# Causal attention beside top-2 experts: one bank for the attention's outputs and one for side products, the last two value products and the expert biases at the end, and a memory set behind each scatter of results

## The chip, the cores and the metric

One Trainium2 chip, one NeuronCore. The metric is the device time of one launch in microseconds; the median of three runs is given, and one more execution was profiled.

## What is computed

The input x is 2 x 1024 rows of 128 numbers (float32), that is 16 tiles of 128 rows, 8 in each batch. Cut to what matters:

```
xn  = layernorm(x)
# attention, one head of 128, causal, within each batch of 1024 rows
q, k, v = xn Wq^T + bq, xn Wk^T + bk, xn Wv^T + bv
a   = softmax(mask(q k^T / sqrt(128))) v
# experts: 16, hidden width 512, each row goes to the 2 with the highest router probability
p   = softmax(xn Wr + br);  gate = the 2 largest p of a row, 0 elsewhere
y_e = relu(xn W1[e] + b1[e]) W2[e] + b2[e]
out = x + a + sum_e gate_e y_e
```

## The kernel before

The program is written by hand for each engine; order and semaphores stand in the code, so each engine does its own list from top to bottom and waits where the list says so.

**Start (to about 31 us).** x is loaded and normalised, transposed to `xT`, the router's logits are made, q, k (transposed, `qT`, `kT`) and `v` projected. VectorE chooses two experts for each row (`choose`) and works out the row's place in a region of DRAM that belongs to the expert (`rank`). GpSimd scatters each tile's normalised rows to these places, 2 x 16 indirect DMAs (L413), each followed by a memory set of 128x512 on a scratch tile `tick` and a wait for it (L415).

**Attention (about 31 to 92 us).** A loop over t = 0..15, one tile of 128 query rows in each step, with i = t mod 8, so tile t looks at i+1 tiles of keys. TensorE's list for step t (`attend_after`, L1069) is: `probs_transposes(t+1)` (L1016, into `pT`), `scores(t+3)` (L1003, into `pS[t%2]`), `carry(t)`, and `attend(t)` (L1047, probabilities times `v`, into PSUM bank `pO[t%2]`). `carry(t)` slips small products into the other bank `pO[(t+1)%2]`: the last ranks at t=0, sums of squares of the expert weights at t=1, 3, 6, 10 (`weight_sums`, L992, 4 experts each), rows of the tile table (L960), hidden biases (L968), the transposes of the dense gate table at t=7 (`dense_transposes`, L975), the products gate x b2 at t=9, 11, 12, 14 (`bias_products`, L982, 128x512 each; bv is one more row of it) and scale factors at t=13 (L987). The bank that `carry` uses must first be empty, so it waits for `o_read`, and the next `attend` into that bank waits until VectorE has read the side product. ScalarE does the exponentials (`softmax`, L513), the copy of the first four transposed tiles (`probsT_copy`, L522), squares and scaled copies of the expert weights (`squares`, `high`). VectorE does `row_max(t+2)` (L742), `inverse_sum(t)`, its part of the copy (L752), `attended(t-1)` (L761: bank times 1/sum plus `xin`, then `o_read`), and one extra a step (router bookkeeping, `scales`, `add_bias` L705, `low` L736). `attended(15)` ends the stage.

**Experts (about 92 to 177 us).** SyncE waits for all scatters of rows (L345) and reads the sorted rows back as 47 tiles of 128 slots (L347), in 7 chunks (`XG`). For tile j TensorE does `hidden(j)` (12 matmuls in float16 parts, L1136 to L1138), `result(j-2)` (L1148, into `pO[j%2]`) and `slot_transpose(j+2)` (L1104). VectorE does `slot_parts(j+2)` (L816, L817), `y_of(j-2)` (L824) into one of six buffers `ybuf`, and `low(e)` for the experts that are left. ScalarE does the ReLUs (L551), `high`, and from tile 16 on 24 diagonal gate matrices `diag`. GpSimd waits for `y_done` and scatters the 128 results to `pairs_dram` (L421), one 512-byte row for each (row, choice). `pairs_dram` is laid out tile, partition, choice.

**End (about 177 to 197 us).** TensorE does 22 matmuls that nobody reads (`KEEP`, L1172). SyncE waits for all scatters of results (L350) and loads `pairs` in 8 DMAs of 2 tiles (L352). `xin` gets the weighted pairs: for tiles 0 to 11 by TensorE (`diag` times pairs, L1180, three groups of 4 tiles, each added by one VectorE instruction `add_sums`, L856), for tiles 12 to 15 by VectorE (`combine`, L846). Five DMAs write `out` (L356), each when its tiles are done (L355).

Of the kernel before, what the change touches and what calls it, by code (L numbers as in the profile page):

```python
# [6 lines left out]
ALU = mybir.AluOpType  # L7
# [8 lines left out]
P = 128  # L16
# [3 lines left out]
def attention_and_top2_experts(nc, x, Wk, bk, Wq, bq, Wv, bv, Wr, br, W1, b1, W2, b2, out):  # L20
# [27 lines left out]
    NSUM = 3  # L48
    KEEP = 22
# [10 lines left out]
    with ExitStack() as ctx:  # L60
# [217 lines left out]
        pairs_v = pairs_dram.rearrange("(t p k) d -> p t k d", p=P, k=K)  # L278
# [14 lines left out]
        SUMS = {1: 0, 3: 1, 6: 2, 10: 3}  # L293
        BIAS = {9: 0, 11: 1, 12: 2, 14: 3}
        HIGH = {4: (0,), 6: (1,), 8: (2,), 10: (3,), 12: (4,), 13: (5,)}
        LOW = {5: (0,), 7: (1,), 9: (2,), 11: (3,), 13: (4,), 14: (5,)}

        HIGH_LATE = {j: (j + 6,) for j in range(E - 6)}
        LOW_LATE = {j: (j + 5,) for j in range(1, E - 5)}

        @block.sync
        def _(sp):
# [54 lines left out]
            sp.wait_ge(out_sent, 16 * 5)  # L357

        @block.gpsimd
        def _(pool):  # L360
# [14 lines left out]
            pool.iota(rows_i[:, :, D:D + 1], pattern=[[K * P, NT], [0, 1]], base=0, channel_multiplier=K)  # L375
# [41 lines left out]
            for j in range(TILES):  # L417
                if j in XG:
# [4 lines left out]
                                        oob_is_err=False).then_inc(y_sent[j % NYB], 16)  # L423

        @block.scalar
        def _(act):
# [72 lines left out]
            def denseT_copy():  # L499
                act.wait_ge(denseT_done, 1)  # L500
                nc.scalar.copy(denseT[:, :], pO[0][:, :]).then_inc(denseT_copied, 1)

            def high(e):
                act.wait_ge(scale_done, e // WG + 1)
                nc.scalar.activation(w1hi[:, e, :], w1[:, e, :], ACT.Copy,
                                     scale=wscale[:, e:e + 1]).then_inc(whi_done, 1)
# [17 lines left out]
            def attention(a, z):  # L524
                softmax(a)
                softmax(a + 1)
                probsT_copy(a)
                for t in range(a, z):
                    if t + 1 < z:
                        probsT_copy(t + 1)  # L530
                    if t + 2 < z:
                        softmax(t + 2)
                    for e in SQUARES.get(t, ()):
                        squares(e)
                    for e in HIGH.get(t, ()):
                        high(e)
                    if t == 2:
                        exponentials()
                    if t == 7:
                        denseT_copy()  # L540

            attention(0, NT)

            act.wait_ge(cf_done, 1)
            for j in range(TILES):
# [9 lines left out]
                if E <= j < E + K * NSUM * G:  # L555
                    k, t = (j - E) % K, (j - E) // K
                    nc.scalar.activation(diag[k][:, t, :], ident[:, :], ACT.Copy,
                                         scale=gate[:, k, t:t + 1]).then_inc(diag_done, 1)

        @block.vector  # L560
        def _(dve):
# [122 lines left out]
            def bias_table():  # L684
                dve.wait_ge(b1_made, 1)
                dve.tensor_copy(b1raw[:, :, :], pO[0][:, 0:NCH * TILE_COLS].rearrange("p (c j) -> p c j", c=NCH)
# [13 lines left out]
            def add_bias(t, g, bank):  # L700
# [3 lines left out]
                dve.wait_ge(o_read, t)  # L704
                dve.tensor_tensor(xin[:, here, :], bank[:, :].rearrange("p (t d) -> p t d", t=G), xin[:, here, :],  # L705
                                  ALU.add).then_inc(b2_added, 1)
                dve.wait_ge(b2_added, g + 1)
# [7 lines left out]
            def factor_tables():  # L715
# [3 lines left out]
                                  pO[0][:, None, 0:TILE_COLS].broadcast_to([P, NCH, TILE_COLS]), ALU.mult)  # L719
                dve.tensor_scalar(cf[:, :].bitcast(I32), pO[0][:, 0:TILE_COLS].bitcast(I32), -1.0, float(254 << 23),  # L720
                                  ALU.mult, ALU.add).then_inc(cf_done, 1)

            def scales(g, bank):
                s = slice(WG * g, WG * g + WG)
# [8 lines left out]
            def low(e):  # L733
                dve.wait_ge(whi_done, e + 1)
                dve.wait_ge(scale_done, e // WG + 1)
# [22 lines left out]
            def attended(t):  # L758
                dve.wait_ge(rinv_done, t + 1)
                dve.wait_ge(o_done, t + 1)  # L760
                dve.scalar_tensor_tensor(out=xin[:, t, :], in0=pO[t % 2][:, 0:D], scalar=rinv[:, t:t + 1],  # L761
                                         in1=xin[:, t, :], op0=ALU.mult, op1=ALU.add).then_inc(o_read, 1)

            def attention(a, z):
                row_max(a)
                row_max(a + 1)
                probsT_copy(a)
                for t in range(a, z):
                    if t + 2 < z:
                        row_max(t + 2)  # L770
                    inverse_sum(t)
                    if t + 1 < z:
                        probsT_copy(t + 1)
                    if t > a:
                        attended(t - 1)
                    if t == 0:
                        rank(NG - 1)
                    if t == 1:
                        tiles_of_experts()
                    if t == 2:  # L780
                        experts_of_tiles()
                    if t == 3:
                        first_rows()
                    if t == 4:
                        rows_of_tiles()
                    if t == 5:
                        bias_table()
                    if t == 6:
                        gates()
                    if t == 12:  # L790
                        dve.wait_ge(scale_done, NW)
                        factors()
                    if t == 13:
                        factor_tables()
                    if t in SUMS:
                        scales(SUMS[t], pO[(t + 1) % 2])
                    if t in BIAS:
                        add_bias(t, BIAS[t], pO[(t + 1) % 2])
# [406 lines left out]
```

## Time and profile before

| | us |
|---|---|
| median of 3 runs (lowest, highest) | 197.53 (197.06, 200.04) |
| the profiled execution, its own time | 199.13 |
| its span, first to last instruction | 197.4 |
| mean granted TensorE clock, share of full | 0.965 |

Times in the rows are microseconds from the start of the span, of the one profiled execution. Engines: PE is TensorE's matmuls and PEld its weight loads, DVE VectorE, ACT ScalarE, POOL GpSimd, SP SyncE, SPq and POOLq DMA issue. The ends of matmuls are modelled. "L1148" is a line of the kernel. A float32 matmul is two records (x2 for one product), so `attend` on n key tiles is x2n.

### The profile page before, as it was taken

What the parts mean: (1) busy time and instruction counts of PE and PEld (TensorE: products, weight loads), DVE (VectorE), ACT (ScalarE), POOL (GpSimd) and SP (SyncE); (2) the same over time, 40 slices, a digit from 0 to 9 for tenths busy, and PEclk for the clock granted to TensorE, in tenths of its full rate; (3) what the DMA queues carried; (4) which work ended last, traced back from release to release, by engine and by line L of the source; (5) the groups of instructions that cost most, each with busy time, mean ns of one, the idle gap of its engine ahead of it and who ended that gap; (6) DMA issues with size and microseconds to landing.
All of it is one profiled execution on the core that took longest, in us unless ns stands there. A gap on an engine that the chain in (4) does not pass through costs nothing.

```text
span 197.4 us, 4998 instructions
## 1 busy us (share of the span) xinstructions
PE 174.0 (88%) x1528; PEld 153.0 (77%) x1528; DVE 114.5 (58%) x445; ACT 117.5 (60%) x347; POOL 104.3 (53%) x150
## 2 busy tenths in 40 slices
PE   6999967978886999878999999999999899888583
PEld 6977544646866665567999999999999899888582
DVE  2868782998576387756898854445554455320061
ACT  3686986485443753620999768876987785620000
POOL 7735888888888880000055555555555455463000
PEclk9999997999998899999999999999999999999759
DMA  5899994111451112555435001000100100000973
GB/s 138 201 356 405 406 407 184 42 42 44 127 147 52 40 31 59 117 121 110 98 88 129 30 24 43 30 10 30 42 30 27 39 17 34 27 17 4 285 242 106
DMA packets 23441, 21.62 MB, mean 110 GB/s; under 512 B 3589, under 2 KB 18259, under 8 KB 23416
## 3 DMA queue, kind: packets, MB, share of 16 engines
q1 hardware_dynamic: 20888, 17.06, 28.6%
q0 software_dynamic: 2528, 4.24, 6.2%
q8 instruction: 13, 0.21, 0.5%
q14 instruction: 12, 0.10, 0.2%
HBM read 14.94 MB, written 7.32 MB: 113 GB/s over the span
## 4 chain that ended last, share of the span: by engine, by line
PE 68%; DVE 15%; issue 6%; DMA 4%; ACT 3%; another core or an unknown queue 1%; POOL 1%; SPq 1%; POOLq 0%; DVEq 0%
PE pO L1148 21%; PE pO L1047 6%; PE pS L1136 6%; PE pS L1138 5%; PE pS L1137 5%; PE pS L871 4%; PE pS L1003 3%; PE pS L1180 3%; PE pS L914 3%; DMA slots<-pairs_dram 3%; PE pT L1104 2%; PE pO L982 2%; DVE pS L742 2%; PE pT L1016 2%; DVE xin L761 2%
## 5 line engine op out<-in xcount | busy, mean ns | idle before, releaser
L421 POOL DMA_INDIRECT pairs_dram<-ybuf,pair x47 | 46.3, 984 | 59.5 <-DVE ybuf L824 47.7
L551 ACT ACTIVATE xT<-pS,b1t 128x128 f32<-128x128 f32 x188 | 55.0, 411 | 23.6 <-PE pS L1138 22.9
L1148 PE MATMUL pO<-w,xT 128*128 x376 | 52.0, 282 | 0.7 <-DVE ybuf L824 0.7
L1148 PEld LDWEIGHTS pO<-w,xT 128*128 128x128 f32 x376 | 45.6, 192 | 0.9 <-ACT xT L551 0.9
L413 POOL DMA_INDIRECT slots_dram<-rows,slotrow x32 | 31.4, 983 | 13.5 <-POOL tick L415 8.6
L1136 PE MATMUL pS<-xT,w1hi 128*128 128x128 f16 x188 | 34.0, 219 | 2.3 <-DVE xT L817 1.4
L1138 PE MATMUL pS<-xT,w 128*128 128x128 f16 x188 | 33.9, 219 | 0.0
L1137 PE MATMUL pS<-xT,w1hi 128*128 128x128 f16 x188 | 33.9, 219 | 0.0
L816 DVE CAST xT<-pT 128x128 f16<-128x128 f32 x47 | 13.7, 291 | 31.3 <-PE pT L1104 28.0
L1136 PEld LDWEIGHTS pS<-xT,w1hi 128*128 x188 | 21.3, 113 | 3.6 <-DVE xT L817 2.0
L1047 PEld LDWEIGHTS pO<-v,probsT 128*128 128x128 f32 x144 | 18.8, 202 | 3.5 <-issue 2.9
L1137 PEld LDWEIGHTS pS<-xT,w1hi 128*128 x188 | 21.4, 114 | 0.0
L1138 PEld LDWEIGHTS pS<-xT,w 128*128 x188 | 21.3, 113 | 0.0
L1047 PE MATMUL pO<-v,probsT 128*128 128x128 f32 x144 | 20.4, 291 | 0.4 <-DVE wscale L730 0.4
L1003 PE MATMUL pS<-kT,qT 128*128 128x512 f32 (+3 forms) x48 | 19.8, 524 | 0.5 <-ACT v L489 0.5
L824 DVE TENSOR_SCALAR ybuf<-pO,cf 128x128 f32<-128x128 f32 x47 | 16.1, 342 | 4.1 <-PE pO L1148 4.1
L522 ACT COPY probsT<-pT 128x512 f32<-128x512 f32 (+3 forms) x16 | 8.1, 505 | 16.6 <-PE pT L1016 10.8
L415 POOL MEMSET tick<- 128x512 f32 x32 | 17.3, 540 | 0.0
L513 ACT ACTIVATE probs<-pS,negm 128x128 f32<-128x128 f32 (+7 forms) x16 | 11.9, 743 | 8.5 <-DVE negm L742 8.2
L742 DVE CUSTOM_DVE_ANT_0 pS<-pS,causal 128x128 f32<-128x128 f32 (+7 forms) x16 | 12.6, 793 | 3.6 <-PE pS L1003 3.5
L817 DVE TENSOR_TENSOR xT<-pT,xT 128x128 f16<-128x128 f32 x47 | 13.7, 292 | 1.6
L1016 PE MATMUL pT<-ident,probs 128*128 128x128 f32 x72 | 11.2, 284 | 3.0 <-ACT probs L513 3.0
(158 smaller groups left out, 278.0 us busy)
## 6 DMA issues: line engine op xcount, KB each, us to landing
w<-in_L_ffn_W SPq DMA_DIRECT2D x8, 1024.0 KB, 8.3
slots<-slots_dram SPq DMA_DIRECT2D x47, 65.0 KB, 1.9
slots<-pairs_dram SPq DMA_DIRECT2D x8, 256.0 KB, 5.4
slots_dram<-slots SPq DMA_DIRECT2D x16, 65.0 KB
xin<-in_L_attn_x SPq DMA_DIRECT2D x4, 256.0 KB, 3.5
out<-xin SPq DMA_DIRECT2D x3, 256.0 KB, 2.3
pairs_dram<-ybuf,pair POOLq DMA_INDIRECT x47
slots_dram<-rows,slotrow POOLq DMA_INDIRECT x32
```

The costliest lines, as they stand in the source:

```text
L413: pool.indirect_dma_start(slots_dram, bass.IndirectOffsetOnAxis(ap=slotrow[:, k, t:t + 1], axis=0), rows_i[:, t, :], None).then_inc(rows_s ...
L415: step(pool.memset(tick[:, :], 0.0))
L421: pool.indirect_dma_start(pairs_dram, bass.IndirectOffsetOnAxis(ap=pair[:, j:j + 1], axis=0), ybuf[:, j % NYB, :], None, bounds_check=NT * ...
L551: ins = nc.scalar.activation(hid[:, j % NHB, here], pA(j)[:, here], ACT.Relu, bias=b1t[:, c, j:j + 1])
L742: dve.tensor_tensor_reduce(out=pS[t % 2][:, 0:n], in0=pS[t % 2][:, 0:n], in1=causal[:, S - n:], scale=-SCALE, scalar=HUGE, op0=ALU.add, op ...
L824: dve.tensor_scalar(ybuf[:, j % NYB, :], pO[j % 2][:, 0:D], cf[:, j:j + 1], None, ALU.mult).then_inc(y_done, 1)
L1003: ins = pe.matmul(pS[t % 2][:, a:z], qT[:, t * P:(t + 1) * P], kT[:, at + a:at + z], start=True, stop=True)
L1047: ins = pe.matmul(pO[t % 2][:, 0:D], probsT[t % 2][:, j // G, j % G * P:(j % G + 1) * P], v[:, t // TB * TB + j, :], start=(j == 0), stop= ...
L1136: pe.matmul(to, w_hi, x_hi, start=True, stop=False)
L1137: pe.matmul(to, w_hi, x_lo, start=False, stop=False)
L1138: ins = pe.matmul(to, w_lo, x_hi, start=False, stop=True)
L1148: ins = pe.matmul(pO[r % 2][:, 0:D], hid[:, r % NHB, c * P:(c + 1) * P], second_weights(r, c), start=(c == 0), stop=(c == NCH - 1))
```

## The change

1. Attention: all value products go to `pO[0]`, all side products to `pO[1]` (`bank_of`); `attend(t)` waits for `o_read >= t`. The lists are reordered: VectorE does `inverse_sum(t-1)`, `attended(t-1)`, its part of the copy, `row_max(t+3)` and then the extra; ScalarE does `softmax(t+2)` ahead of `probsT_copy(t+1)`.
2. `weight_sums` and `scales` run twice, on 8 experts each (SG), in place of four times on 4. `high` and `low` are put at other steps; 4 experts' `low` run in the attention in place of 6, 12 among the expert tiles in place of 10, two tiles nearer to their use.
3. The last two value products (t = 14, 15), `dense_transposes` and the four `bias_products` move behind the last expert tile, with `attended(14)`, `attended(15)` and the four `add_bias`. The 22 matmuls of `KEEP` are taken out.
4. The sums of pairs by TensorE are cut as 4, 4, 2, 2 tiles; six output DMAs in place of five.
5. `pairs_dram` is laid out partition, tile, choice: what a partition reads of two tiles is one run of 2 KB, before two runs of 1 KB; its rows for one tile are 16 KB apart, before 1 KB.
6. GpSimd does a memory set of 128x384 on `tick`, and waits for it, behind each indirect DMA of results.

```diff
-    NSUM = 3
-    KEEP = 22
+    SUM_TILES = [(0, 4), (4, 8), (8, 10), (10, 12)]
+    NDIAG = SUM_TILES[-1][1]
+    LAST = 2
+    SG = 8
...
-        pairs_v = pairs_dram.rearrange("(t p k) d -> p t k d", p=P, k=K)
+        pairs_v = pairs_dram.rearrange("(p t k) d -> p t k d", t=NT, k=K)
...
-        SUMS = {1: 0, 3: 1, 6: 2, 10: 3}
-        BIAS = {9: 0, 11: 1, 12: 2, 14: 3}
-        HIGH = {4: (0,), 6: (1,), 8: (2,), 10: (3,), 12: (4,), 13: (5,)}
-        LOW = {5: (0,), 7: (1,), 9: (2,), 11: (3,), 13: (4,), 14: (5,)}
+        SUMS = {2: 0, 10: 1}
+        HIGH = {4: (0,), 5: (1,), 6: (2,), 7: (3,), 11: (4,), 12: (5,)}
+        LOW = {6: (0,), 11: (1,), 12: (2,), 13: (3,)}
-        LOW_LATE = {j: (j + 5,) for j in range(1, E - 5)}
+        LOW_LATE = {j: (j + 3,) for j in range(1, E - 3)}
+        def bank_of(t):
+            return pO[0] if t < NT - LAST else pO[(TILES - NT + t) % 2]
...
-            for n, (a, z) in enumerate(((12, 14), (0, 4), (14, 16), (4, 8), (8, 12))):
+            for n, (a, z) in enumerate(((12, 14), (0, 4), (14, 16), (4, 8), (8, 10), (10, 12))):
...
-            pool.iota(rows_i[:, :, D:D + 1], pattern=[[K * P, NT], [0, 1]], base=0, channel_multiplier=K)
+            pool.iota(rows_i[:, :, D:D + 1], pattern=[[K, NT], [0, 1]], base=0, channel_multiplier=K * NT)
...
                                         oob_is_err=False).then_inc(y_sent[j % NYB], 16)
+                step(pool.memset(tick[:, 0:384], 0.0))
...
+            for t in range(NT - 1):
+                if t + 2 < NT:
+                    softmax(t + 2)
+                probsT_copy(t + 1)
...
+            denseT_copy()
...
+            for t in range(NT - 1):
+                if t >= 1:
+                    inverse_sum(t - 1)
+                    attended(t - 1)
+                probsT_copy(t + 1)
+                if t + 3 < NT:
+                    row_max(t + 3)
...
+            attended(NT - 2)
+            attended(NT - 1)
+            for g, bank in enumerate((pT[1], pA(3), pT[0], pT[1])):
+                add_bias(g, bank)
+            dve.wait_ge(b2_added, NG)
             combine(6)
             add_sums(0)
             combine(7)
             add_sums(1)
             add_sums(2)
+            add_sums(3)
...
-                if t >= 2:
-                    pe.wait_ge(o_read, t - 1)
+                if t >= NT - LAST:
+                    pe.wait_ge(y_done, TILES - NT + t + 1)
+                elif t >= 1:
+                    pe.wait_ge(o_read, t)
...
+                carry(t)
+                if t < NT - LAST:
+                    attend(t)
...
-                    pe.wait_ge(o_read, NT)
+                    pe.wait_ge(o_read, NT - LAST)
+                    pe.wait_ge(cf_done, 1)
...
             result(TILES - 2)
             addresses(TILES + 1)
+            dense_transposes()
             result(TILES - 1)
-            pe.wait_ge(xs_lo, TILES)
+            attend(NT - 2)
+            pe.wait_ge(b2_in, 16 * 2 * G)
+            pe.wait_ge(denseT_copied, 1)
+            bias_products(0, pT[1])
+            attend(NT - 1)
             pe.wait_ge(relu_done, TILES)
-            for _ in range(KEEP):
-                pe.matmul(pT[0][:, 0:P], ident[:, :], ident[:, :], start=True, stop=True)
-            for n in range(NSUM):
-                pe.wait_ge(diag_done, K * (G * n + G))
+            bias_products(1, pA(3))
+            bias_products(2, pT[0])
+            pe.wait_ge(b2_added, 1)
+            bias_products(3, pT[1])
+            for n, (a, z) in enumerate(SUM_TILES):
+                pe.wait_ge(diag_done, K * z)
```

## Rows read from the trace of the kernel before

**Rows 1.** The page: busy time, share of the span, instructions of each engine.
```profile
PE 174.0 (88%) x1528; PEld 153.0 (77%) x1528; DVE 114.5 (58%) x445; ACT 117.5 (60%) x347; POOL 104.3 (53%) x150
```

**Rows 2.** Busy time in stretches: PE, PEld, DVE, ACT, POOL; PEclk, DMA share, GB/s.
```profile
40.00:50.00 10.00, 8.37 (x50) 5.97 (x50) 8.81 (x32) 6.79 (x18) 8.33 (x12) 1.00 0.13 42
60.00:70.00 10.00, 8.83 (x45) 6.86 (x46) 4.72 (x18) 5.71 (x17) 8.35 (x11) 0.83 0.13 40
```

**Rows 3.** Timeline of the attention: PE, DVE and SPq; start, duration, idle before.
```profile
61.17 0.66 PE L975 MATMUL pO<-ident,dense 128*128 128x128 f32 x4 [1.91 <-DVE xin L761]
...
75.12 1.12 PE L982 MATMUL pO<-b2rows,denseT 128*128 128x512 f32 x2 [0.43 <-DVE xin L761]
76.21 18.64 SPq L347 DMA_DIRECT2D slots<-slots_dram  x31
...
85.11 1.04 PE L1016 MATMUL pT<-ident,probs 128*128 128x128 f32 x8
86.18 0.69 DVE L752 COPY probsT<-pT 128x512 f32<-128x512 f32 x1 [1.07 <-PE pT L1016]
88.15 3.51 PE L1047 MATMUL pO<-v,probsT 128*128 128x128 f32 x30
91.77 0.35 DVE L761 SCALAR_TENSOR_TENSOR xin<-pO,rinv,xin 128x128 f32<-128x128 f32 x1 [1.44 <-PE pO L1047]
92.70 0.25 PE L1136 MATMUL pS<-xT,w1hi 128*128 128x128 f16 x1 [0.82 <-DVE xT L817]
```

**Rows 4.** Stretch 30 to 92.4 us, the bias products alone: PE, PEld; clock, DMA.
```profile
30.00:92.40 62.40, 4.40 (x8) 1.20 (x8) 0.95 0.30 83
```

**Rows 5.** Timeline of VectorE at one expert tile.
```profile
101.64 0.29 DVE L816 CAST xT<-pT 128x128 f16<-128x128 f32 x1 [0.19 <-PE pT L1104]
101.96 0.29 DVE L817 TENSOR_TENSOR xT<-pT,xT 128x128 f16<-128x128 f32 x1
102.17 0.34 DVE L824 TENSOR_SCALAR ybuf<-pO,cf 128x128 f32<-128x128 f32 x1
102.43 0.74 DVE L736 SCALAR_TENSOR_TENSOR w<-w,wscale,w1hi 128x512 f16<-128x512 f32 x1
103.36 0.29 DVE L816 CAST xT<-pT 128x128 f16<-128x128 f32 x1 [0.19 <-PE pT L1104]
```

**Rows 6.** Timeline of GpSimd: scatters of rows, then scatters of results.
```profile
42.18 0.97 POOL L413 DMA_INDIRECT slots_dram<-rows,slotrow  x1 [0.28 <-POOL tick L415]
43.15 0.54 POOL L415 MEMSET tick<- 128x512 f32 x1
43.97 0.97 POOL L413 DMA_INDIRECT slots_dram<-rows,slotrow  x1 [0.28 <-POOL tick L415]
...
171.79 0.98 POOL L421 DMA_INDIRECT pairs_dram<-ybuf,pair  x1 [2.29 <-DVE ybuf L824]
...
179.03 0.98 POOL L421 DMA_INDIRECT pairs_dram<-ybuf,pair  x1 [0.30 <-issue]
```

**Rows 7.** The chain of waits from 177 us on: start, duration, what.
```profile
177.00 0.36 DVE ybuf L824
...
179.03 2.15 DMA pairs_dram<-ybuf,pair
...
188.23 5.72 PE pS L1180 x32
...
193.97 0.69 DVE xin L856
```

**Rows 8.** The loads of pairs: their issue (L352), and issue to landing.
```profile
L352 SPq DMA_DIRECT2D slots<-pairs_dram x8: 387/469/470, 181.3 to 184.8; - x8
...
DMA to landing us min/median/max: 2.8/5.4/6.1
```

**Rows 9.** Busy time in stretches, columns as in group 2: weights' loads, then the end.
```profile
14.00:18.00 4.00, 4.00 (x21) 2.38 (x20) 3.44 (x20) 2.76 (x5) 1.09 (x1) 1.00 1.05 406
...
187.00:188.00 1.00, 0.04 (x1) 0.00 (x0) 0.62 (x3) 0.00 (x0) 0.00 (x0) 0.50 1.05 364
```

More of the change, by code:

```diff
@@ L522, in probsT_copy @@
                 nc.scalar.copy(probsT[t % 2][:, 0, 0:n], pT[0][:, 0:n]).then_inc(pt_act, 1)
[L524 to L542, printed above, removed]
+            softmax(0)
+            softmax(1)
+            probsT_copy(0)
+            for t in range(NT - 1):
+                if t + 2 < NT:
+                    softmax(t + 2)
+                probsT_copy(t + 1)
+                for e in SQUARES.get(t, ()):
+                    squares(e)
+                for e in HIGH.get(t, ()):
+                    high(e)
+                if t == 3:
+                    exponentials()
             act.wait_ge(cf_done, 1)
@@ L554, in _ @@
                     high(e)
-                if E <= j < E + K * NSUM * G:
+                if j == E:
+                    act.wait_ge(gates_done, 1)
+                if E <= j < E + K * NDIAG:
                     k, t = (j - E) % K, (j - E) // K
@@ L760, in attended @@
                 dve.wait_ge(o_done, t + 1)
-                dve.scalar_tensor_tensor(out=xin[:, t, :], in0=pO[t % 2][:, 0:D], scalar=rinv[:, t:t + 1],
+                dve.scalar_tensor_tensor(out=xin[:, t, :], in0=bank_of(t)[:, 0:D], scalar=rinv[:, t:t + 1],
                                          in1=xin[:, t, :], op0=ALU.mult, op1=ALU.add).then_inc(o_read, 1)
[L764 to L798, printed above, removed]
-                    for e in LOW.get(t, ()):
-                        low(e)
-                attended(z - 1)
@@ L803, in _ @@
-            attention(0, NT)
+            row_max(0)
+            row_max(1)
+            probsT_copy(0)
+            row_max(2)
+            for t in range(NT - 1):
[5 more added lines that the diff above has]
+                    row_max(t + 3)
+                if t == 0:
+                    rank(NG - 1)
+                if t == 1:
+                    tiles_of_experts()
+                if t in SUMS:
+                    scales(SUMS[t], pO[1])
+                if t == 3:
+                    experts_of_tiles()
+                if t == 4:
+                    first_rows()
+                if t == 5:
+                    rows_of_tiles()
+                if t == 6:
+                    bias_table()
+                if t == 7:
+                    gates()
+                if t == 11:
+                    dve.wait_ge(scale_done, E // SG)
+                    factors()
+                if t == 12:
+                    factor_tables()
+                for e in LOW.get(t, ()):
+                    low(e)
@@ L805, in pairs_of @@
+            for t in range(NT - LAST, NT):
+                inverse_sum(t)
             def pairs_of(n):
@@ L1062, in carry @@
[L1062 to L1079 removed]
+                if t == 10:
+                    pe.wait_ge(b1_read, 1)
+                    weight_sums(1, bank)
@@ L1081, in _ @@
+                if t == 12:
+                    pe.wait_ge(scale_done, 2)
+                    factor_rows(bank)
             scores(0)
             scores(1)
-            attend_after(0, NT)
+            probs_transposes(0)
+            scores(2)
+            for t in range(NT - 1):
+                probs_transposes(t + 1)
+                if t + 3 < NT:
+                    scores(t + 3)
+                carry(t)
+                if t < NT - LAST:
+                    attend(t)
             ids = {}
```

94 lines of the change are left out of this document (33 added, 61 removed).

## The prediction, made blind

> **What bounds the kernel now.** I read four views: the busy times of the page, the busy times in stretches, the chain of waits, and the timeline where the chain crosses between engines. TensorE is busy 88% of the span [rows 1] and no other engine over 60%, but that share averages four stages. In the expert stage TensorE is without gaps; one tile takes 1.72 us, the distance of two casts on VectorE [rows 5]. The attention is TensorE's too, but with holes: from 60 to 70 us it is busy 8.83 of 10 us at a mean granted clock of 0.83, and from 40 to 50 us 8.37, with VectorE busy 8.81 [rows 2]. The holes are where a side product waits for its bank: 1.91 us ahead of the transposes of the gate table, 0.43 us ahead of a bias product, both for VectorE [rows 3]. In the end stage hardly anything computes: from the last result at 177.0 us the chain is a scatter, the loads of pairs, TensorE's sums at half clock, an addition and an output DMA [rows 7, 9]. So the change takes work from a stage in which TensorE is the bound and puts it into one in which it idles.
>
> **The end of the attention (part 3).** Now the last transposes of probabilities begin at 85.11 us, the first expert matmul at 92.70 [rows 3]. Between them lie a bias product, both last value products (30 records in 3.51 us, so 0.117 us a record) and `attended(15)`. With these gone, the first expert tile hangs on VectorE's copy, which ends at 86.87, then on a slot transpose (I estimate 0.4 us with its wait) and the slot's two parts; from the end of `attended(15)` (92.12) to the first expert matmul it is 0.58 us now. The steps without a row may take some 0.3 us more: 86.87 + 0.4 + 0.58 + 0.35 = 88.2. Gain 4.5 us.
>
> **The rest of the attention (parts 1 to 3).** Four bias products are 4.40 us of TensorE [rows 4]. Three stand before 85 us: 3.3 us, and 0.4 for the wait of the one shown: 3.7. The gate table's transposes give back 0.66 and their wait of 1.91: 2.6. Two sums of squares fewer, with the chains on VectorE behind them, and a clock that may stay up where it fell between 60 and 70 us I count at nothing; they are the upper end, some 2 us more. What may be late next is VectorE: its new list waits for `scores(t+3)` inside step t, and each `attend(t)` now waits for `attended(t-1)`, since both use one bank. In large steps the transposes and scores lie between these two and cover it. In steps 1 to 3, where VectorE's extras are long and its stretch is 8.81 of 10 busy, nothing does: I take 1.0 us back, 0 to 3 as bounds. ScalarE's list keeps its work and has room (6.79 of 10). Sum of attention: 4.5 + 3.7 + 2.6 - 1.0 = 9.8 us, so the first expert matmul is at 82.9. Two floors: the slots' loads begin at 76.21 and do not move, as the scatters of rows pace themselves (1.79 us each [rows 6]), so nothing starts before some 79 us; and if waits merely move to other places, only busy time is saved, 4.5 + 3.3 + 0.66 - 3 = 5.5 us. Range 5.5 to 13. Later loads are not late: 31 of them are issued in 18.64 us, 0.6 us each against 1.72 us a tile.
>
> **The expert stage (parts 2 and 6).** Twelve experts' `low` in place of ten ride on tiles. On such a tile VectorE does 0.29, 0.29, 0.34 and 0.74 us, 1.66 of 1.72 [rows 5]; that is covered, but without room. `low(j+3)` in step j leaves one tile of slack. I take 0.2 us, 0 to 1. The memory set: of 512 columns it takes 0.54 us, of 384 0.405 if the time goes by columns, 0.54 at most. The period of scatter plus set is 43.97 - 42.18 = 1.79 us with 512 [rows 6]; with 384 it is 1.65 (to 1.79). GpSimd's tile then takes 1.65 of 1.72 us: hidden, as long as tiles come singly. At the end they come bunched: six scatters start between 171.79 and 179.03 us. With the set, the sixth starts at 171.79 + 5 x 1.65 = 180.04: 1.0 us later, 1.7 by the upper price plus 2 to 3 of backlog if the period is above the tile's. The chain of waits goes through this last scatter [rows 7], so it counts in full. I take 1.0, and 0.7 to 3.5 as bounds. Below nothing I see no way: the last scatter's own DMA (2.15 us to landing) starts ahead of its set.
>
> **The end (parts 3 to 5).** Where the kept-busy matmuls were, TensorE has after its last result (about 177.0): 14 records (1.6), a bias product (1.1), 16 records (1.9), two bias products (2.2), to 183.8, and one more when VectorE has added the first, to 184.9. The first pairs land 2.8 us after the first issue at 181.3 [rows 8], with the memory sets at 185.1. So this work just fits under the scatter and the load. Its cover is about 0.2 us; a slower list would push the first sums, but these wait for later pairs anyhow. VectorE has two values (0.35 each) and four additions like that of 193.97 (0.69), done by about 185.5; it first gets pairs later. The gate table's transposes lie in the wait before the last result.
>
> Loads: the last issue is at 184.8, landing up to 6.1 us later [rows 8], so I put the last pairs at 190.6 now. Packets of 2 KB moved 406 GB/s with the weights, 1 KB ones 364 at the same DMA share [rows 9]: 2.1 MB in 5.2 in place of 5.8 us, gain 0.6. That the new rows lie 16 KB apart has no row here: bounds are a gain of 0.9 and, if the rate halves, a loss of 5; I take 0.6 since the share is full in both rows. The Trainium skill ("DMA: Bandwidth & Descriptors", Specifications) asks 512 bytes or more for full rate, which both have; by that rule the gain is nothing and the end 0.6 us later. The rows, which differ at equal share, speak for some gain, though their direction of use differs.
>
> After the last pairs: now 32 records in 5.72 us, partly at clock 0.50 [rows 7, 9]. Then 8 records for two tiles: 0.94 at full clock, 1.9 at half; I take 1.2. Then 0.15 for the wait, 0.46 for an addition half as wide (between 0.35 for 128 columns and 0.69 for 512), and what follows the last addition now, 197.4 - 194.66 = 2.74. The sum: 190.6 + 1.0 - 0.6 + 1.2 + 0.15 + 0.46 + 2.74 = 195.55, against 197.4: gain 1.9 us, with the memory set's 1.0 already taken off.
>
> A page of the Trainium skill, "TensorE: Matmul & The Clock Gate", Part 1, says that "the default state is throttled, and activity releases the throttle". This case's trace agrees: after the idle stretch ahead of the first sums the granted clock is 0.50 at 187 us. By that rule the clock falls again in the pauses between pairs, and the last 8 records cost 1.9, the end 0.7 us later; if the real work up to 184.9 holds it, 0.3 us sooner. My 1.2 is between the two prices from the rows.
>
> **Sum.** 9.8 + 1.9 - 0.2 = 11.5 us off a span of 197.4: 185.9. The profiled execution took 199.13 by its own time, 1.7 more than its span and 1.6 more than the median of the runs; taking the same 11.5 off the median 197.53 gives 186.0 us.
>
> **Rivals.**
> A second case, *the one bank serialises*: value products wait for VectorE in every step, also the large ones. For it speaks that VectorE is 8.81 of 10 busy early [rows 2]; against it that `attended(t-1)` heads its list. Only busy time is saved, 5.5 in place of 9.8: 190.3 us.
> A third, *the new layout is slow to read*: 16 KB between rows, no row for or against. The load takes up to 5 us more, all on the chain: 188 to 191, about 189.5.
> A fourth, *the change does more than counted*: clock held, sums' waits gone, sets cheap: attention gains 12.5, end 3: 182.2.
> The one on the other side, *GpSimd becomes the bound*: if VectorE's instructions hold up the memory set (or it them), the period of a scatter grows above the tile's 1.72, six buffers fill, and VectorE and then TensorE wait for scatters. The last scatter would start at about 88.4 + 46p and the end come 16.5 us later. It eats the whole gain from p = 2.01 on, and at p = 2.1 ends at 201.5 us, slower by 2%. That needs a set of over 0.8 us where 512 columns took 0.54 in the attention, beside a busier VectorE; this speaks strongly against.
>
> **How the numbers follow.** Chances: as forecast 0.60, one bank 0.15, slow layout 0.09, more than counted 0.12, GpSimd the bound 0.04 (0.03 of it slower by over 2%). 2% of 197.53, about what a measurement tells from no change, is 4 us: faster needs under 193.6. All cases but the last are there: faster 0.95, same 0.02, slower 0.03. The range 181.5 to 191.3 takes in the second and fourth case and most of the third.
>
> **What would show it.** First expert matmul at about 83 us (over 87: the one bank). The pauses of PE in the attention ahead of side products gone. Scatters in the expert stage at the tile's distance, and a set of about 0.4 us. Last scatter 1 us later against the last result than now. Pairs landing within 9 us of the first issue (over 12: the layout). Granted clock at 1.00 or 0.50 in the last sums. The forecast is wrong if the tile's distance in the expert stage rises above 1.75 us, or the attention ends after 87.

## The result, and the profile after

| | us |
|---|---|
| after, median of 10 runs (lowest, highest) | 206.19 (204.84, 207.08) |
| before, median of 10 runs beside them | 198.55 (196.5, 201.91) |
| ratio after / before | 1.043, 95% interval 1.038 to 1.047 |
| span of the profiled execution after, clock | 204.9, 0.95 |

The medians hold all executions; the ratios leave out those that took over 1.5% longer than the fastest of their kernel in the same batch.

The forecast was 186.0 us, with 0.95 on faster. The kernel is 4% slower: the case that I gave 0.04, GpSimd as the bound, is what happened.

The page of the changed kernel, its first part, busy time by engine; it answers to [rows 1].

```profile
PE 170.9 (83%) x1480; PEld 149.1 (73%) x1480; DVE 113.7 (55%) x436; ACT 117.5 (57%) x347; POOL 124.8 (61%) x197
```

The same page, fourth part, shares of the chain by engine:

```profile
POOL 34%; PE 24%; issue 23%; DVE 12%; DMA 3%; ACT 2%; POOLq 1%; SPq 0%; DVEq 0%
```

TensorE is less busy than before, in share and in sum; GpSimd has 20.5 us more, and it alone is 34% of the chain, where before it was 1%. No engine's share of busy time shows the bound: GpSimd is busy 61% only. "issue" at 23% of the chain is the hint that the rest of its time passes without anything that counts as work.

Timeline of TensorE in the changed kernel, its first expert matmul:

```profile
81.35 0.22 PE L1128 MATMUL pS<-xT,w1hi 128*128 128x128 f16 x1 [1.67 <-DVE xT L816]
```

Timeline of GpSimd in the changed kernel, the first scatter of results and two later ones:

```profile
88.28 1.00 POOL L427 DMA_INDIRECT pairs_dram<-ybuf,pair  x1 [14.34 <-DVE ybuf L823]
...
141.23 0.98 POOL L427 DMA_INDIRECT pairs_dram<-ybuf,pair  x1 [0.78 <-POOL tick L430]
142.19 0.45 POOL L430 MEMSET tick<- 128x384 f32 x1
143.42 0.98 POOL L427 DMA_INDIRECT pairs_dram<-ybuf,pair  x1 [0.77 <-POOL tick L430]
```

The attention did what it was to do: the first expert matmul is at 81.35 us in place of 92.70 [rows 3]. Then scatters come every 2.19 us where TensorE could deliver a tile every 1.72: 0.98 for the scatter, 0.45 for the set, and 0.77 of idle behind the waited set. I had that idle at 0.28, from the scatters of rows [rows 6]. The chain of waits of the changed kernel resolves the 0.77:

```profile
141.23 0.98 POOL pairs_dram L427
142.21 0.44 POOL tick L430
142.65 0.02 issue
142.68 0.03 POOLq L427
142.71 0.53 issue
143.24 0.02 POOLq L426
143.25 0.16 issue
143.42 0.98 POOL pairs_dram L427
```

("issue" is time for which the profile shows neither work nor a wait.) Behind the set comes a register instruction of the scatter's own line on GpSimd's queue (L427), then 0.53 us in which nothing shows, a wait (L426), 0.16 us, and the scatter. All of it stands in the list behind the wait for the set, so it cannot run while the set does.

How the slow scatters reach the others shows in three views. First the busy times in stretches (columns as in group 2) of the kernel before:

```profile
140.00:150.00 10.00, 10.00 (x125) 10.00 (x124) 5.05 (x18) 7.96 (x28) 5.89 (x6) 1.00 0.09 35
```

The same stretch of the changed kernel:

```profile
140.00:150.00 10.00, 7.88 (x89) 7.27 (x88) 3.44 (x13) 5.50 (x21) 6.13 (x11) 1.00 0.08 28
```

And VectorE in it, timeline of the changed kernel, two results in a row:

```profile
141.38 0.35 DVE L823 TENSOR_SCALAR ybuf<-pO,cf 128x128 f32<-128x128 f32 x1 [1.30 <-DMA pairs_dram<-ybuf,pair]
...
143.56 0.35 DVE L823 TENSOR_SCALAR ybuf<-pO,cf 128x128 f32<-128x128 f32 x1 [1.31 <-DMA pairs_dram<-ybuf,pair]
```

With six result buffers full, VectorE waits for an old scatter ahead of each result, TensorE for VectorE, and matmuls fill 7.88 of 10 us in place of 10.00. At the end GpSimd is several scatters behind: the last result is ready at 179.02, the last scatter starts 10.4 us later. The last one in the changed kernel, and the chain from it:

```profile
189.46 2.15 DMA pairs_dram<-ybuf,pair
191.74 3.05 DMA slots<-pairs_dram
194.93 7.20 PE pS L1182 x48
```

The last scatter starts at 189.46, 10.4 us later than before [rows 6], although the first started 9.9 us sooner (88.28 against 98.2). TensorE meanwhile had done everything it had; its mean granted clock from 184 to 194 us is 0.70, and the sums begin at 0.50, the lower level (1.2 GHz).

### The profile page after: what moved, and what is told of

It is laid out like the page before. It is cut to its first block, busy times and chain, and to the rows that moved or that the text cites. A ratio compares the mean times of both kernels' runs of the same rounds, so it can differ in the third digit from the quotient of the medians.

```text
span 204.9 us, 4970 instructions
## 1 busy us (share of the span) xinstructions
PE 170.9 (83%) x1480; PEld 149.1 (73%) x1480; DVE 113.7 (55%) x436; ACT 117.5 (57%) x347; POOL 124.8 (61%) x197
## 4 chain that ended last, share of the span: by engine, by line
POOL 34%; PE 24%; issue 23%; DVE 12%; DMA 3%; ACT 2%; POOLq 1%; SPq 0%; DVEq 0%
POOL pairs_dram L427 21%; POOL tick L430 10%; PE pS L1007 4%; PE pS L1182 4%; PE pO L1039 3%; PE pS L919 3%; DVE pS L745 3%; PE pT L1020 2%; PE pO L893 2%; DMA slots<-pairs_dram 1%; DMA pairs_dram<-ybuf,pair 1%; PE pT L884 1%; PE pO L973 1%; PE pS L926 1%; DVE xin L764 1%
## 5 line engine op out<-in xcount | busy, mean ns | idle before, releaser
L427 POOL DMA_INDIRECT pairs_dram<-ybuf,pair x47 | 46.5, 990 | 50.0 <-POOL tick L430 31.8
L552 ACT ACTIVATE xT<-pS,b1t 128x128 f32<-128x128 f32 x188 | 54.1, 377 | 27.4 <-PE pS L1130 20.3
L1141 PE MATMUL pO<-w,xT 128*128 x376 | 52.8, 284 | 6.2 <-DVE ybuf L823 5.1
L1128 PE MATMUL pS<-xT,w1hi 128*128 128x128 f16 x188 | 34.9, 223 | 3.2 <-DVE xT L816 2.9
L1130 PE MATMUL pS<-xT,w 128*128 128x128 f16 x188 | 35.0, 223 | 0.0
L1129 PE MATMUL pS<-xT,w1hi 128*128 128x128 f16 x188 | 35.0, 223 | 0.0
L1039 PE MATMUL pO<-v,probsT 128*128 128x128 f32 x144 | 21.0, 294 | 4.5 <-DVE xin L764 3.0
L1129 PEld LDWEIGHTS pS<-xT,w1hi 128*128 x188 | 21.6, 115 | 0.1
L1130 PEld LDWEIGHTS pS<-xT,w 128*128 x188 | 21.6, 115 | 0.0
L430 POOL MEMSET tick<- 128x384 f32 x47 | 21.2, 451 | 0.0
L421 POOL MEMSET tick<- 128x512 f32 x32 | 17.3, 539 | 0.0
L745 DVE CUSTOM_DVE_ANT_0 pS<-pS,causal 128x128 f32<-128x128 f32 (+7 forms) x16 | 12.1, 762 | 7.2 <-issue 4.3
L1182 PE MATMUL pS<-slots,qT 128*128 128x128 f32 x24 | 5.8, 329 | 11.0 <-DMA slots<-pairs_dram 11.0
```

Of the source, the lines that this page charges most:

```text
L421: step(pool.memset(tick[:, :], 0.0))
L427: pool.indirect_dma_start(pairs_dram, bass.IndirectOffsetOnAxis(ap=pair[:, j:j + 1], axis=0), ybuf[:, j % NYB, :], None, bounds_check=NT * ...
L430: step(pool.memset(tick[:, 0:384], 0.0))
L552: ins = nc.scalar.activation(hid[:, j % NHB, here], pA(j)[:, here], ACT.Relu, bias=b1t[:, c, j:j + 1])
L745: dve.tensor_tensor_reduce(out=pS[t % 2][:, 0:n], in0=pS[t % 2][:, 0:n], in1=causal[:, S - n:], scale=-SCALE, scalar=HUGE, op0=ALU.add, op ...
L1039: ins = pe.matmul(bank_of(t)[:, 0:D], probsT[t % 2][:, j // G, j % G * P:(j % G + 1) * P], v[:, t // TB * TB + j, :], start=(j == 0), stop ...
```

## Experiments

Time is the median of the runs of one batch, the ratio is to the kernel before on the same chip.

| run | what | median us | ratio, 95% interval |
|---|---|---|---|
| e1 | no sets behind results | 184.75 | 0.939, 0.930 to 0.947 |
| e2 | sets, wait for the one before | 191.59 | 0.971, 0.964 to 0.978 |
| e3 | sets of 4 columns, waited | 191.14 | 0.969, 0.962 to 0.977 |
| e4 | kernel before plus the waited set | 220.57 | 1.113, 1.099 to 1.127 |
| e5 | kernel before, bounds check on scatters of rows | 205.25, one run | |
| e6 | e2 with 512 columns behind rows | 184.69 | 0.924, 0.918 to 0.929 |
| e7 | e1, 4 columns behind rows | 204.67 | 1.024, 1.015 to 1.032 |
| e8 | e1, old layout of pairs | 187.29 | 0.936, 0.930 to 0.943 |
| e10 | e1 again | 186.07 | 0.932, 0.927 to 0.938 |
| e11 | e8 again, beside e10 | 186.41 | 0.935, 0.929 to 0.940 |
| e12 | e1, 256 columns behind rows | 183.26 | 0.922, 0.915 to 0.929 |
| e13 | e1, last two value products in the attention | 187.83 | 0.933, 0.924 to 0.942 |
| e14 | e7 with a bounds check as spacing | 189.01 | 0.948, 0.935 to 0.961 |
| e15 | e1, 128 columns behind rows | 201.13 | 1.013, 1.001 to 1.026 |
| e16 | e6, 256 columns behind rows | 181.83 | 0.914, 0.906 to 0.922 |

### The set alone, taken out and put in (e1, e4)

e1:
```diff
-                step(pool.memset(tick[:, 0:384], 0.0))
```

> The changed kernel without the memory sets. Theory A (GpSimd is the bound of the expert stage because it waits for each memory set; all else of the change gains): period of scatters back to the tile's 1.72 us, expert stage 2.19 - 1.72 = 0.47 us shorter on each of 46 tiles, so some 20 us off the 206.2: 185 to 187 us, ratio to the kernel before 0.94. Theory B (the new layout or the new order holds the expert stage, the set only fills the time): the period stays above 2 us and the time above 200.

e4, the kernel before with this one line added behind its scatter of results (L421 of before):
```diff
+                step(pool.memset(tick[:, 0:384], 0.0))
```

> The kernel before with only the memory set of 128x384 and its wait behind each scatter of results. Theory A: period 2.19 us, the last scatter starts at 98.2 + 46 x 2.19 = 198.9 in place of 179.0, so 20 us longer: about 218 us, ratio 1.10. Theory B: within 2% of the kernel before.

184.75 us, ratio 0.939, and 220.57 us, ratio 1.113: theory A on both sides (e1's median is 0.25 us under its range). In e4 the period is 2.19 us too (scatters at 120.77 and 122.96). Theory B falls: the layout and the new order hold nothing up in the expert stage. From e1 to the changed kernel the one line costs 21 us, from before to e4 some 22 to 23. GpSimd in e1, timeline:

```profile
120.66 0.98 POOL L427 DMA_INDIRECT pairs_dram<-ybuf,pair  x1 [0.75 <-DVE ybuf L822]
122.39 0.98 POOL L427 DMA_INDIRECT pairs_dram<-ybuf,pair  x1 [0.74 <-DVE ybuf L822]
```

Distance 1.73 us, and it is VectorE that GpSimd waits for. The idle ahead of a scatter is as long as in the changed kernel, but here no set of 0.45 us stands beside it, and 0.98 + 0.75 fits into a tile.

### The wait or the set (e2, e3, e6)

e3 only changes the width:
```diff
-                step(pool.memset(tick[:, 0:384], 0.0))
+                step(pool.memset(tick[:, 0:4], 0.0))
```

> The set cut to 4 columns, the wait kept. Theory A1: period 0.98 + 0.1 (the set) + 0.77 = 1.85 us, still above the tile's 1.72: 186 + 46 x 0.13 = 192 us. Theory A2: as without sets, 186 us.

191.14 us, as theory A1 had it (192). GpSimd in e3, timeline:

```profile
121.38 0.99 POOL L427 DMA_INDIRECT pairs_dram<-ybuf,pair  x1 [0.77 <-DVE ybuf L823]
122.35 0.14 POOL L430 MEMSET tick<- 128x4 f32 x1
123.26 0.98 POOL L427 DMA_INDIRECT pairs_dram<-ybuf,pair  x1 [0.77 <-issue]
```

The set shrank from 0.45 to 0.14 us, the 0.77 stayed, the period is 1.88. A set of no width to speak of, but waited for, still makes GpSimd the bound. The idle is put down to VectorE, to issue or to the set from one scatter to the next, and it is 0.77 to 0.79 each time: it is not the named releaser that matters but what the queue has to do.

e2 keeps the width and moves the wait:
```diff
-        tick = sb("tick", [P, 512], F32)
+        tick = sb("tick", [P, 768], F32)
...
-                step(pool.memset(tick[:, 0:384], 0.0))
+                half = slice(384 * (j % 2), 384 * (j % 2) + 384)
+                pool.memset(tick[:, half], 0.0).then_inc(pool_step, 1)
+                made[0] += 1
+                if j:
+                    pool.wait_ge(pool_step, made[0] - 1)
```

> The same number and width of memory sets (two halves of a wider scratch tile in turn), but GpSimd waits for the set before the last and not for the one just issued. Theory A1 (what costs is that the next scatter can be prepared only when the set has ended, 0.77 us of idle): period 0.98 + 0.45 + 0.30 = 1.73 us, about the tile's, so 186 to 189 us. Theory A2 (the set itself, or its meeting with VectorE, costs): period stays near 2.19 and the time near 206.

The period is what A1 said, the time is not. GpSimd in e2, timeline, two scatters of results and, last, a set behind the scatters of rows:

```profile
122.77 0.98 POOL L427 DMA_INDIRECT pairs_dram<-ybuf,pair  x1 [0.31 <-POOL tick L431]
123.73 0.45 POOL L431 MEMSET tick<- 128x384 f32 x1
124.50 0.98 POOL L427 DMA_INDIRECT pairs_dram<-ybuf,pair  x1 [0.31 <-POOL tick L431]
...
78.89 0.75 POOL L421 MEMSET tick<- 128x768 f32 x1
```

TensorE in e2, timeline, where it waits for the first slots:

```profile
85.67 0.69 PE L1100 MATMUL pT<-ident,slots 128*128 128x128 f32 x2 [5.03 <-DMA slots<-slots_dram]
```

The idle fell from 0.77 to 0.31, the period is 1.73. But my edit had a side effect: the sets behind the scatters of rows cover the whole scratch tile, so they grew to 768 columns and 0.75 us, the rows were complete later, the loads of slots began at 83.22 us (the text below says 85), and TensorE stood 5.03 us for the first slots, until 85.67. e6 is e2 with `tick[:, 0:512]` in those sets:
```diff
-                    step(pool.memset(tick[:, :], 0.0))
+                    step(pool.memset(tick[:, 0:512], 0.0))
```

> As the run with the late wait, but the sets behind the scatters of rows keep their 512 columns (there they had grown to 768 with the scratch tile, and the loads of slots began at 85 us). Theory A1: the sets behind results cost nearly nothing with the late wait: 185 to 187.5 us, first scatter of results at about 86 us and the last at some 168. Theory A2 (the width of the set costs also then): above 189.

184.69 us, ratio 0.924. So the same sets in the same number cost nothing when GpSimd does not wait for the one just issued. A1 is shown: the late wait alone takes 0.46 us out of the period (0.77 to 0.31) and brings it to the tile's, with the set at its full 0.45. The width alone takes out 0.31 and leaves the period at 1.88, above the tile's (e3). Both stand in one line, scatter, set, preparation, and the step of the prediction had the preparation too short.

### Why 0.77 and not 0.28 (e5)

```diff
-                                            rows_i[:, t, :], None).then_inc(rows_sent, 16)
+                                            rows_i[:, t, :], None, bounds_check=E * REGION - 1,
+                                            oob_is_err=False).then_inc(rows_sent, 16)
```

> The kernel before, with a bounds check on the 32 scatters of rows, which are followed by a set of 512 columns and its wait in both. Theory A1a (the 0.77 us behind a waited set is the preparation of a scatter with a bounds check, against 0.28 us of one without): idle ahead of a scatter of rows rises from 0.28 to 0.77 us, period 1.79 to 2.28, the loads of slots begin some 15 us later, at about 91. Theory A1b (the 0.77 us comes from the wait for VectorE's results that these scatters have besides): the idle stays 0.28.

GpSimd in e5, timeline, two scatters of rows; it answers to [rows 6]:

```profile
42.90 0.97 POOL L413 DMA_INDIRECT slots_dram<-rows,slotrow  x1 [0.80 <-POOL tick L416]
43.86 0.55 POOL L416 MEMSET tick<- 128x512 f32 x1
45.21 0.97 POOL L413 DMA_INDIRECT slots_dram<-rows,slotrow  x1 [0.80 <-POOL tick L416]
```

SyncE's queue in e5, timeline, where the loads of slots begin; it answers to [rows 3]:

```profile
92.61 7.20 SPq L347 DMA_DIRECT2D slots<-slots_dram  x12
```

0.28 became 0.80, the period 2.31, and the loads of slots moved from 76.2 to 92.6 us: A1a. The two kinds of scatter that I took for one differ by this argument. Its 0.5 us do not show where scatters follow each other with nothing to wait for: there the gap is 0.30 us with the check too [rows 6].

### The layout and the late value products (e8, e10, e11, e13)

e8 and e11:
```diff
-        pairs_v = pairs_dram.rearrange("(p t k) d -> p t k d", t=NT, k=K)
+        pairs_v = pairs_dram.rearrange("(t p k) d -> p t k d", p=P, k=K)
...
-            pool.iota(rows_i[:, :, D:D + 1], pattern=[[K, NT], [0, 1]], base=0, channel_multiplier=K * NT)
+            pool.iota(rows_i[:, :, D:D + 1], pattern=[[K * P, NT], [0, 1]], base=0, channel_multiplier=K)
```

> The changed kernel without sets and with the pairs in DRAM in the layout of before (runs of 1 KB). If the rows of 406 and 364 GB/s speak for the loads of pairs: 0.6 us slower than without sets in the new layout, about 185.4. If 16 KB between rows costs more than longer runs give: faster than 184.75, up to 5 us. If neither: 184.75.

> The changed kernel without sets behind results, on the same chip as the three beside it. 184.75 us again, ratio 0.93 to 0.94.

> The same with the layout of before for the pairs in DRAM. If the longer runs help the loads of pairs as the rows of 406 and 364 GB/s say: 0.6 us above the run beside it; if the 2.6 us between the old layout and the late-wait kernel on one chip is the layout's: 2 to 3 us above; if it is noise of chips: equal.

e8 came out 2.6 us above e6 on the same chip, but e6 differs from it by the sets too. e11 is only 0.3 above e10 on one chip, with intervals that overlap nearly in full. So the layout is worth less than these runs can tell from nothing: the loss of up to 5 us that I feared is not there, and the 0.6 us of my step is neither shown nor excluded (the intervals are 1.1 us to each side). The Trainium skill's rule that I weighed ("DMA: Bandwidth & Descriptors", Specifications: full rate from 512 bytes on) fits 0.932 against 0.935, but so would my 0.6 us.

e13 puts `attend(14)`, `attend(15)` and their additions back in the attention (LAST = 0, so that `attend(14)` is in the loop again, `attend(15)` right behind it, `attended` behind each of the last two `inverse_sum`):

> No sets behind results, and the last two value products with their additions back in the attention (the bias products stay at the end). By the prediction's own step the two products are 30 records of 0.117 us and one addition: first expert matmul 3.5 to 4 us later, and nothing gained at the end as the loads of pairs hide it: 188.3 to 189. If the loads of slots are the floor at 79 us instead: only some 2 to 3 us slower.

The first expert matmul is at 83.43 us against 80.45 in e10: 3.0 us, under the 3.5 to 4 that the records add up to. In e10 TensorE waited 1.10 us for the slots at 78.39, so a floor hides a part. And the same attention lists gave 80.41 (e1) to 81.69 us (e3) in seven profiles, so the 3.0 us could as well be 1.7. (The profiled execution of e13 is the longest of its four, 189.41 us.) In time nothing is left of it: the medians are 1.8 us apart, but the ratios are 0.933 and 0.932, with up to 0.009 to each side. The expected loss of 2 to 3 us was not found. That moving the two value products to the end makes this kernel faster is not shown.

### The sets behind the scatters of rows (e7, e12, e14, e15, e16)

With the slots as a floor I made the scatters of rows faster. e7, and likewise e12 with 256 and e15 with 128 columns:
```diff
-                    step(pool.memset(tick[:, :], 0.0))
+                    step(pool.memset(tick[:, 0:4], 0.0))
```

> The changed kernel without sets behind results and with sets of 4 columns behind rows. If the scatters of rows are the floor of the first expert tile (slot transposes waited 0.94 us for the loads of slots): period 1.38 in place of 1.79 us, loads begin at about 64 us, first expert matmul some 1 to 2 us sooner than 80.4, 183 to 184.5 us in all. If the attention's own end is the bound: 184.8 as without sets.

Both expectations missed: 204.67 us, 20 us above e1. Timeline of e7 in the start, all engines:

```profile
35.72 0.58 ACT L495 COPY v<-pS 128x512 f32<-128x512 f32 x1 [6.60 <-remote]
36.05 0.96 POOL L419 DMA_INDIRECT slots_dram<-rows,slotrow  x1 [0.28 <-POOL tick L421]
37.02 0.12 POOL L421 MEMSET tick<- 128x4 f32 x1
37.41 0.96 POOL L419 DMA_INDIRECT slots_dram<-rows,slotrow  x1 [0.28 <-POOL tick L421]
...
42.15 0.59 ACT L495 COPY v<-pS 128x512 f32<-128x512 f32 x1 [5.84 <-remote]
42.19 0.30 DVE L744 CUSTOM_DVE_ANT_0 pS<-pS,causal 128x128 f32<-128x128 f32 x1 [8.48 <-remote]
```

Busy times of e7 in the stretch from 34 to 42 us (columns as in group 2):

```profile
34.00:42.00 8.00, 0.00 (x0) 0.00 (x0) 0.00 (x0) 0.58 (x1) 6.33 (x13) 0.50 0.15 50
```

From 34 to 42 us TensorE and VectorE do nothing and ScalarE one copy, while GpSimd sends a scatter every 1.36 us. The word "remote" says that no event of the profile released them. The DMA engines are busy 15% only. The four copies of `v` had their inputs in PSUM long before: TensorE's last product for them ended at 26.7 us.

> No sets behind results, and sets of 256 columns (between 4, which made it 20 us slower, and 512) behind the scatters of rows: period about 0.97 + 0.33 + 0.28 = 1.58 us. Theory C (a scatter every 1.36 us keeps the other engines from going on, the set's use is to space them): between 4 and 512 columns in time too, with idle of ScalarE and VectorE from 26 to 45 us that nothing of the program releases, 186 to 195 us. If only the loads of slots matter: 183.5 to 184.7.

> No sets behind results, sets of 128 columns behind rows: period 0.97 + 0.23 + 0.28 = 1.48 us, between 1.36 (slow) and 1.57 (fast). Theory C1 with a sharp turn: either as with 256 columns, 182.5 to 183.5 us, or a standstill of some us at 26 to 45 us and 186 to 200. I expect a part of the standstill: about 188.

> No sets behind results; behind the scatters of rows sets of 4 columns as in the slow run, but each scatter has a bounds check, which spaced them by 0.5 us more in another run: period 0.97 + 0.13 + 0.80 = 1.90 us. Theory C1 (it is the distance of the scatters that lets the other engines go on): no standstill from 26 to 45 us; loads of slots begin some 3.5 us later than with 512 columns, at 79 to 80 us, so about 188 us. Theory C2 (the set's width itself matters): the standstill is there again, over 200 us.

> Sets of 384 columns behind results with the late wait, of 256 behind rows. If late-waited sets cost nothing: 183.3 us, as without them. If they space the last scatters and so spare a stall near the end: 1 us less; if they delay the last scatter: 1 us more.

The same stretch in e15 (128 columns, period 1.46):

```profile
34.00:42.00 8.00, 7.23 (x32) 4.78 (x33) 3.33 (x12) 4.76 (x16) 6.35 (x12) 0.61 0.13 43
```

And in e14 (4 columns, period 1.88 by the bounds check):

```profile
34.00:42.00 8.00, 7.57 (x47) 5.84 (x46) 6.96 (x30) 5.86 (x18) 4.34 (x8) 1.00 0.13 42
```

The period in e12 (256 columns), timeline of GpSimd:

```profile
42.15 0.96 POOL L419 DMA_INDIRECT slots_dram<-rows,slotrow  x1 [0.28 <-POOL tick L421]
43.12 0.33 POOL L421 MEMSET tick<- 128x256 f32 x1
43.72 0.97 POOL L419 DMA_INDIRECT slots_dram<-rows,slotrow  x1 [0.28 <-POOL tick L421]
```

By period: 1.36 us gives 204.67, 1.46 gives 201.13, 1.57 (e12) gives 183.26. That is not between 4 and 512 columns in time, as I expected of e12, nor a partial loss, as of e15, but a sharp turn between 1.46 and 1.57 us. e14 tells distance from set: its sets are as small as in e7, its scatters farther apart, nothing stands still, and 189.01 us is what later slots explain (loads from 79.4 us, for which TensorE waited 7.30 us). C1 is shown at these five spacings: what a set behind a scatter does for the others is keep scatters apart. (e14 adds a bounds check as well; the sets of 512 columns keep the scatters 1.79 us apart without one, and nothing stands still there either.) What exactly they wait for is open; that it is the supply of their instructions, which also comes by DMA (the page lists two queues of the kind "instruction", q8 and q14), is my guess and was not tried.

e16 has 256 columns behind rows and late-waited sets behind results: 181.83 us, ratio 0.914, the lowest of all runs, 8.6% under the kernel before. It came out as the case "1 us less" had it. Against e12 (0.922) the late-waited sets would be worth nearly 1%, and e6 (0.924) against e10 and e1 (0.932, 0.939) points the same way, but the runs of each pair were on different chips, and the intervals of e12 and e16 touch. It is not shown, and its cause is open. One stall of 2.3 to 2.5 us, put down to "remote" on a cast of VectorE, is in 8 of the 11 profiles without sets behind results (before, e1, e7, e8, e10, e12, e13, e15) and in none of the 6 with them. That could be the gain. But e11, without sets and without the stall, takes 82.0 us from its first scatter of results to its last, as long as e10 and e12 with it (81.7), and e14, without both, 79.5; e2, e6 and e16 take 80.1.

## Why the prediction was wrong, point by point

**End of the attention, rest of the attention: right.** The first expert matmul was to be at 82.9 us; it is at 81.35 (80.41 in e1). The gain of 9.8 us is 11.35. VectorE's 1.0 us back was too much, or the two sums fewer were worth something; I did not separate them. What I had as covered was not quite: six value products of the changed kernel wait for `attended` (t = 1 to 4, 8 and 13), 3.0 us in all, and one of these steps, t = 13 with 0.82 us, is a large one. The case of the one bank was there in part, and its price was small. The floor of 79 us was nearer than I thought: in e1 and e10 TensorE waited 0.94 and 1.10 us for the first slots. How well one profile measures this gain is a limit too: e4 has the attention of the kernel before, line for line, and its first expert matmul is at 95.23, not 92.70 us, with a granted clock of 0.83 from 50 to 60 us where the other has 1.00. By e4 the gain is 13.9 us.

**The expert stage: here it failed.** The step is: "The period of scatter plus set is 43.97 - 42.18 = 1.79 us with 512 [rows 6]; with 384 it is 1.65". It measured 2.19. The set was 0.45 in place of 0.405, and the idle behind it 0.77 in place of 0.28. The row I took it from was a scatter without a bounds check (e5). Here the sum went over the threshold that matters: 1.65 and 1.79 both lie near the tile's 1.72, 2.19 far above it, and 46 times 0.47 is 21.6 us. The rows that would have told me were in the trace of before: a scatter of results that has to wait for its result starts 0.77 us after the result is ready. VectorE in the kernel before, timeline; the scatter is the one at 171.79 [rows 6]:

```profile
170.68 0.34 DVE L824 TENSOR_SCALAR ybuf<-pO,cf 128x128 f32<-128x128 f32 x1
```

The result ends at 171.02; for the scatter at 176.46 the distance is 0.78 us. Behind a waited set each scatter is such an isolated one. The 0.28 us that I took hold for a scatter without the check behind a waited set, the 0.30 us of [rows 6] for one with it that has nothing to wait for. Neither is the case of the change.

**The rival on the other side: the right place, the wrong price.** "The last scatter would start at about 88.4 + 46p and the end come 16.5 us later": with p = 2.19 that is 189.1 and 205.6, and it was 189.46 and 204.9. The 16.5 us count the set's 1.0 a second time, since p holds it already; 15.4 were measured. I gave it 0.04 since it "needs a set of over 0.8 us". It needed a gap, and I had named only the set and VectorE as ways to get one. The same formula with 1.65 to 1.79 as the only bounds made the bounds too narrow: what was unknown was the wait, and I had bounded only the width.

**The end: right in e1 and in the changed kernel, and not as firm as that sounds.** Without the set (e1) the last scatter starts at 166.93 and the span ends at 182.4, 15.5 us, against 18.4 before: 2.9 us gained, and the forecast was 1.9 with the set's 1.0 taken off, so 2.9. But e10 is the same kernel, and there it is 17.5 us (167.62 to 185.1), a gain of 0.9. The last 32 records of sums, of 8 tiles, begin 0.65 us later behind the last scatter and take 1.4 us longer; that makes the difference. From the chains of waits, e1 and then e10:

```profile
175.63 2.02 PE pS L1181 x16
177.66 2.04 PE pS L1181 x16
...
176.97 5.45 PE pS L1181 x32
```

e1 has the clock at 1.00 through the sums, 16 records in 2.0 us. Busy times of e1 in the stretch just ahead of those 32 records (columns as in group 2):

```profile
175.00:176.00 1.00, 0.36 (x3) 0.40 (x4) 0.96 (x4) 0.00 (x0) 0.00 (x0) 1.00 0.98 365
```

Timeline of e1 in the sums, a matmul and the last addition:

```profile
177.66 0.46 PE L1181 MATMUL pS<-slots,qT 128*128 128x128 f32 x2
...
179.72 0.42 DVE L854 TENSOR_TENSOR xin<-pS,xin 128x256 f32<-128x256 f32 x1 [0.47 <-PE pS L1181]
```

In e10 TensorE had stood still for 2.17 us for the pairs, until 176.97, and in the middle of the sums the granted clock fell: 0.66 from 178 to 179 us, 0.50 from 179 to 181. In e1 it had stood still for 1.28 us at that place, and the clock stayed. The last 8 records, for which I took 1.2 us, took 1.1 in e1 and 1.4 in e10. Which of the two one gets is not a thing that the change fixes: real work up to about 172 us ran in both. In the changed kernel the work ended at 184 and the sums began at 194.9, at the lower level, and the clock was at 1.00 from 199 on. Its end is 15.4 us all the same, as long as e1's: its 48 records ran without a pause for pairs. The rule of the Trainium skill that activity releases the throttle ("TensorE: Matmul & The Clock Gate", Part 1) fits the changed kernel's rise during the sums; it does not say which of e1 and e10 one gets. Whether the layout's part (0.6) is in the gain, these runs can't tell.

**The whole without the set.** e1 is at ratio 0.939; 186.0 of 197.53, the forecast with the set, was 0.942, and 0.937 with the set's 1.0 us off; e10 is at 0.932. That agreement is better than that of the parts, and in so far luck: by the profiles of before and e1 the attention gained 12.3 us in place of 9.8 and the span 15.0 in place of 12.5, while the medians of that batch are 13.2 apart. The miss of 20 us is the one line.

## What to carry to other kernels

A wait for an instruction just issued exposes all the preparation that its queue has to do for the next one. Price it from an isolated instance of that next instruction, with the same arguments, not from back-to-back ones. Before a step is called hidden at 96% of the bound's period, ask what gap would undo it: here 0.07 us was the room and 0.5 us the error. Where a filler instruction has to space a DMA stream, let it wait for the one before the last (e6, e16), and check the other engines for idle time that nothing releases before making the stream denser.

## What the runs showed of the hardware

- A bounds check on an indirect DMA costs GpSimd's queue about 0.5 us: idle behind a waited set 0.28 without it, 0.80 with it (e5). With the check and nothing to wait for, the gap is 0.30.
- A waited memory set costs more than its width: 0.14 us for 4 columns, 0.45 for 384, 0.54 for 512, 0.75 for 768, each with that idle behind it.
- Scatters of 128 rows of 520 bytes every 1.36 or 1.46 us bring TensorE, VectorE and ScalarE to a standstill for microseconds at a time, at a DMA share of 0.13 to 0.15 (from 34 to 42 us); every 1.57 us or more they do not (e7, e15, e12, e14). For VectorE and ScalarE the profile calls the wait "remote"; what they wait for is open.
- The same kernel ran its last 32 records of sums in 4.1 us in one profile (e1, clock 1.00) and in 5.45 in another (e10, clock down to 0.50).
